# Start of a fused attention and feed-forward kernel: the constants' block dropped, x's first tile loaded and projected ahead of the second

## The chip, the cores and the metric

One Trainium2 chip; the same program runs on its 8 cores, each on one sequence of the batch of 8. The metric is device time in microseconds (us) of the slowest core, the median of several runs.

## The reference, cut to what matters

For each sequence x (2048 x 2048, float32): a layer norm, then multi-head attention with low-rank (latent) projections, then a second layer norm and a gated feed-forward layer with ternary weights, each with its residual. Only the first steps matter here:

```
n  = layernorm(x)                       # mean and variance of each row
cq = rmsnorm(n @ w_dq) * g_q            # 512 columns
kv = rmsnorm(n @ w_dkv) * g_kv          # 512 columns
kr = rope(n @ w_ukrope)                 # 64 columns
... heads, causal softmax, w_o, x + attention ...
... layernorm, sigmoid(x1) * x2, w3, residual ...
```

## The kernel before

The program is a row of blocks, with a barrier of all engines at the end of each: "init" (constants), "main" (projections, attention, output projection and second norm), "e0" and "ffn". Inside a block each engine has its own hand-written list of instructions, and semaphores order them.

**init (L215 to L232).** SP issues six loads: the identity for PE's transposes (idn_sb), the causal mask (mask_sb), the rope tables of the keys (ktc, kts) and the two gains (gq_sb, gkv_sb), and waits until all have landed (s_c at 96, 16 for each load). DVE sets onesr, the two epsilons in cst, and the two v buffers. Then comes the barrier.

**main, first stage.** x comes in 16 tiles of 128 rows (1 MB each), into three buffers xs. For tile t:

- SP: `xload` (L269) loads xs; from t = 3 on it waits for s_nm, the norm that frees the buffer. L291 issues tiles 0 to 2 at once, the loop at L293 the others, the query rope tables (cos_sb, sin_sb) behind tile 5, and `ltrans` (L282), a transposing DMA of the finished latents.
- POOL: L349 issues four loads of the projection weights wlat, cast from float32 to bfloat16 in flight, one for each quarter of the contraction.
- DVE: `stats` (L820), `norm` (L832, writes lt), `xevac` (L925, one half of the transposed tile out of PSUM), `post` (L845, gains and rope, writes tok). The list at L933 is stats(0), then for each t: stats(t+1), norm(t), post(t-2), xevac(t).
- ACT: `lnsqrt` (L721), `xevac` (L745, the other half), `rms` (L728). The list at L753 is lnsqrt(0), then for each t: lnsqrt(t+1), rms(t-2), xevac(t).
- PE: `xtrans` (L508) transposes lt in 16 pieces, `latents` (L527) projects: 16 contraction steps of three matmuls (512, 512 and 64 columns). L544 to L551: both of the first two tiles are transposed, and then each quarter of the weights is used for tile 0 and tile 1 as it lands. From tile 2 on (L552) the loop is xtrans(t+1), latents(t).

Each engine runs its list strictly in order. A DMA is spread over the core's 16 DMA engines; SP's transfers are on one queue (q1 in the profile, hardware) and POOL's on another (q0, software). The attention stage begins after all 16 tiles, the ffn block after the barrier behind main.

Of the kernel before, what the change touches and what calls it, by code (L numbers as in the profile page):

```python
# [101 lines left out]
def build():  # L102
# [109 lines left out]
    PP, PO = 6 * 512, 7 * 512  # L212

    s_c, s_i = sem("const"), sem("init")
    with nc.Block("init") as blk:  # L215
        @blk.sync
        def _(e):
            e.dma_start(idn_sb[:, :], idn_hbm.ap()).then_inc(s_c, 16)
            e.dma_start(mask_sb[:, :], mask_hbm.ap()).then_inc(s_c, 16)
            e.dma_start(ktc[:, :], kc_hbm.ap()).then_inc(s_c, 16)  # L220
            e.dma_start(kts[:, :], ks_hbm.ap()).then_inc(s_c, 16)
            e.dma_start(gq_sb[:, :], gq_hbm.ap()).then_inc(s_c, 16)
            e.dma_start(gkv_sb[:, :], gkv_hbm.ap()).then_inc(s_c, 16)
            e.wait_ge(s_c, 96)

        @blk.vector
        def _(e):
            e.memset(onesr[:, :], 1.0)
            e.memset(cst[:, 0:1], 1e-5)
            e.memset(cst[:, 1:2], 1e-6)  # L230
            for i in range(2):
                e.memset(vv[i][:, :], 1.0)  # L232

    s_x = [sem(f"x{i}") for i in range(3)]
    s_xp, s_xa, s_xv = sem("xp"), sem("xT_act"), sem("xT_dve")
# [30 lines left out]
    with nc.Block("main") as blk:  # L266
        @blk.sync
        def _(e):
            def xload(t):  # L269
                if t >= 3:  # L270
                    e.wait_ge(s_nm, t - 2)
                e.dma_start(xs[t % 3][:, :],
                            x_hbm.ap()[t * 128:(t + 1) * 128, :]
                            ).then_inc(s_x[t % 3], 16)

            def gload(c):
                if c >= 2:
                    e.wait_ge(s_ga, c - 1)
                e.dma_start(gb[c % 2][:, :], chunk_src(c)
                            ).then_inc(s_g[c % 2], 16)  # L280

            def ltrans(t):  # L282
                e.wait_ge(s_tok, t + 1)
                if t >= 4:
                    e.wait_ge(s_L[t % 4], 16 * (t // 4))
                e.dma_start_transpose(
                    L[:, :].rearrange("p (a b) -> p a b", b=2048)
                    [:, :, t * 128:(t + 1) * 128],
                    tok[t % 3][:, :]).then_inc(s_L[t % 4], 16)

            for t in range(3):  # L291
                xload(t)
            for t in range(NT):  # L293
                if t + 3 < NT:
                    xload(t + 3)
                if t == 2:
                    e.dma_start(cos_sb[:, :], qc_hbm.ap()).then_inc(s_cs, 16)
                    e.dma_start(sin_sb[:, :], qs_hbm.ap()).then_inc(s_cs, 16)
                if t >= 2:
                    ltrans(t - 2)  # L300
            ltrans(NT - 2)
            ltrans(NT - 1)

            for c in ATT_ABS.get(0, []) + ATT_ABS.get(1, []):
                gload(c)

            def xoload(n):
                t = TILES[n]
                if n >= 4:
                    e.wait_ge(s_xw[n % 4], 16 * (n // 4))  # L310
                e.dma_start(xo[n % 4][:, :],
                            x_hbm.ap()[t * 128:(t + 1) * 128, :]
                            ).then_inc(s_xo[n % 4], 16)

            for s in range(NS):
                e.wait_ge(s_eC, s + 1)
                if s >= 3:
                    e.wait_ge(s_pv, s - 2)
                e.dma_start_transpose(
                    PT[s % 3][:, :].rearrange("p (a b) -> p a b", b=128),  # L320
                    P[s % 3][:, :]).then_inc(s_pt[s % 3], 16)
                for c in ATT_ABS.get(s + 2, []):
                    gload(c)
                if s == 122:
                    e.wait_ge(s_sC, 120)
                    xoload(0)
                    e.wait_ge(s_pv, 120)
                    xoload(1)
            xoload(2)
            e.wait_ge(s_pv, 128)  # L330
            xoload(3)
            for c in OUT_ABS[0][0:2]:
                gload(c)
            out_c = [c for n in range(15) for c in OUT_ABS[n]][2:]
            for n in range(NT):
                t = TILES[n]
                for c in out_c[ABS_OUT * n:ABS_OUT * n + ABS_OUT]:
                    gload(c)
                e.wait_ge(s_ad, 4 * (n + 1))
                e.dma_start(xnew_hbm.ap()[t * 128:(t + 1) * 128, :],  # L340
                            xo[n % 4][:, :]).then_inc(s_xw[n % 4], 16)
                if n >= 1 and n + 3 < NT:
                    xoload(n + 3)
            for i in range(4):
                e.wait_ge(s_xw[i], 64)
# [103 lines left out]
        def _(e):  # L449
# [77 lines left out]
            def latents(t, k0, k1):  # L527
# [13 lines left out]
                if k1 == KC:  # L541
                    ins.then_inc(s_lat, 1)

            xtrans(0)  # L544
            xtrans(1)
            e.wait_ge(s_xa, 2)
            e.wait_ge(s_xv, 2)
            for q in range(4):
                e.wait_ge(s_wl[q], 16)
                for t in range(2):  # L550
                    latents(t, 4 * q, 4 * q + 4)  # L551
            xtrans(2)  # L552
            for t in range(2, NT):
# [152 lines left out]
        def _(e):  # L706
# [38 lines left out]
            def xevac(t):  # L745
                e.wait_ge(s_xp, 2 * t + 1)
                if t >= 3:
# [2 lines left out]
                             ps[:, PP:PP + 512].bitcast(BF16), AF.Copy  # L750
                             ).then_inc(s_xa, 1)

            lnsqrt(0)  # L753
            for t in range(NT + 2):
                if t + 1 < NT:
                    lnsqrt(t + 1)
                if t >= 2:
                    rms(t - 2)
                if t in (8, 12):
                    qk_group((t - 8) // 4)  # L760
                if t < NT:
                    xevac(t)
                for c in LAT_ABS.get(t, []):
                    absum(c)
# [54 lines left out]
        def _(e):  # L819
# [25 lines left out]
            def post(t):  # L845
                b0 = 1536 * (t % 2)
                c = 44 + 2 * (t % 2)
                k = tok[t % 3]
                e.wait_ge(s_rs, t + 1)
                r = 48 + 2 * (t % 2)  # L850
                e.reciprocal(stat[:, r:r + 2], stat[:, c:c + 2])
                if t >= 3:
                    e.wait_ge(s_L[(t - 3) % 4], 16 * ((t - 3) // 4 + 1))
                kr = ps[:, b0 + 1024:b0 + 1088].rearrange(
                    "p (a b) -> p a b", b=32)
                cb = ktc[:, t * 32:(t + 1) * 32].unsqueeze(1).to_broadcast(
                    [128, 2, 32])
                sb_ = kts[:, t * 32:(t + 1) * 32].unsqueeze(1).to_broadcast(
                    [128, 2, 32])
                k0 = 128 * (t % 2)  # L860
                t0 = krt[:, k0:k0 + 64].rearrange("p (a b) -> p a b", b=32)
                t1 = krt[:, k0 + 64:k0 + 128].rearrange("p (a b) -> p a b", b=32)
                e.tensor_tensor(t0, kr, cb, op=OP.mult)
                e.tensor_tensor(t1, kr, sb_, op=OP.mult)
                e.drain()
                for kind in range(2):
                    g = (gq_sb, gkv_sb)[kind]
                    e.scalar_tensor_tensor(
                        k[:, kind * 512:(kind + 1) * 512],
                        ps[:, b0 + kind * 512:b0 + (kind + 1) * 512],  # L870
                        stat[:, r + kind:r + kind + 1], g[:, :],
                        op0=OP.mult, op1=OP.mult)
                kd = k[:, 1024:1152].rearrange("p (a b) -> p a b", b=64)
                e.tensor_tensor(
                    kd[:, :, 0:32],
                    krt[:, k0:k0 + 32].unsqueeze(1).to_broadcast([128, 2, 32]),
                    krt[:, k0 + 96:k0 + 128].unsqueeze(1).to_broadcast([128, 2, 32]),
                    op=OP.subtract)
                e.tensor_tensor(
                    kd[:, :, 32:64],  # L880
                    krt[:, k0 + 32:k0 + 64].unsqueeze(1)
                    .to_broadcast([128, 2, 32]),
                    krt[:, k0 + 64:k0 + 96].unsqueeze(1).to_broadcast([128, 2, 32]),
                    op=OP.add).then_inc(s_tok, 1)
# [40 lines left out]
            def xevac(t):  # L925
                e.wait_ge(s_xp, 2 * t + 2)
                if t >= 3:
                    e.wait_ge(s_lat, t - 2)
                e.tensor_copy(xT[t % 3][:, 1024:2048],
                              ps[:, PO:PO + 512].bitcast(BF16)  # L930
                              ).then_inc(s_xv, 1)

            stats(0)  # L933
            for t in range(NT + 2):
                if t + 1 < NT:
                    stats(t + 1)
                if t < NT:
# [491 lines left out]
```

## Time and profile before

| what | us |
|---|---|
| median of 3 runs, slowest core | 3264.71 (3254.36, 3264.71, 3267.96) |
| the profiled execution: span of its slowest core, core 1 (first to last instruction) | 3250.6 |
| spans of the 8 cores | 3231.0 to 3250.6 |
| busy in the span: PE / ACT / DVE | 2916.4 / 1754.1 / 1334.7 |

The profiled execution's own time is given as its span alone; that lies 14.1 us under the median of the runs, which also hold what comes before the first and after the last instruction. All rows are of core 1, in us from the start of its span. An instruction's "idle before" names what released it. A packet is one row of a transfer as the profile counts it; a queue's share is the time that its packets took, as a share of all 16 engines over the stretch.

### The profile page before, as it was taken

How to read it: one execution, taken by the hardware profiler on the slowest of the kernel's cores; microseconds unless marked ns; L12 is line 12 of the kernel's file. 1: busy time of each engine (PE TensorE's matmuls, PEld its weight loads, DVE VectorE, ACT ScalarE, POOL GpSimd, SP SyncE). 2: the span in 40 equal slices, each digit the busy share in tenths (PEclk: the TensorE clock that was granted, in tenths of full speed). 3: DMA queues.
4: the chain of work that ended last, by engine and by line, in shares of the span. 5: the costliest groups of instructions: out<-in, count | busy, mean ns of one | idle time of the engine just before them, and what ended most of it. 6: DMA issues, size and time to landing. Idle time of an engine off the chain costs nothing.

```text
span 3250.6 us, 44345 instructions; the slowest of 8 cores (3231.0 to 3250.6 us)
## 1 busy us (share of the span) xinstructions
PE 2916.4 (90%) x16514; PEld 1414.6 (44%) x16514; DVE 1334.7 (41%) x1859; ACT 1754.1 (54%) x1650; POOL 257.2 (8%) x302
## 2 busy tenths in 40 slices
PE   4878898898866777769999999999999999999999
PEld 2444454454433433334444444444444444444444
DVE  4647777776642323334444432222222222222222
ACT  1226666666542333356666666555566666665553
POOL 0012222222200000000000000111100000000110
PEclk9989999999977888889999999999999999999999
DMA  9519999999897777768877774666644444444663
GB/s 217 125 42 162 185 181 178 182 180 182 176 147 164 229 212 222 210 216 259 250 240 238 258 175 157 217 214 207 220 164 153 147 154 156 151 149 154 207 206 118
DMA packets 401937, 601.50 MB, mean 185 GB/s; under 512 B 313904, under 2 KB 313904, under 8 KB 361024
## 3 DMA queue, kind: packets, MB, share of 16 engines
q1 hardware_dynamic: 385664, 544.86, 60.9%
q0 software_dynamic: 16064, 53.82, 8.1%
q8 instruction: 136, 2.23, 0.3%
q14 instruction: 73, 0.60, 0.1%
HBM read 509.21 MB, written 33.55 MB: 167 GB/s over the span
## 4 chain that ended last, share of the span: by engine, by line
PE 56%; DMA 0%; ACT 0%; issue 0%; POOL 0%; DVE 0%; POOLq 0%; DVEq 0%; ACTq 0%
PE ps L1305 37%; PE ps L1327 19%; DMA stg<-w_p 0%; POOL y L1187 0%; ACT wq L1210 0%; ACT Bs L1214 0%; ACT L1210 0%; DVE wq L1231 0%; DVE BB L1242 0%; POOLq L1186 0%; DVEq L1239 0%; DVEq L1230 0%; POOLq L1190 0%; ACTq L1205 0%
## 5 line engine op out<-in xcount | busy, mean ns | idle before, releaser
L1305 PE MATMUL ps<-BB,wq 128*128 128x512 bf16 x5632 | 1217.6, 379 | 14.0 <-DVE wq L1231 14.0
L1305 PEld LDWEIGHTS ps<-BB,wq 128*128 128x128 bf16 x5632 | 551.4, 98 | 679.6 <-issue 16.3
L1231 DVE TENSOR_TENSOR wq<-wq,Bs 128x2048 bf16<-128x2048 bf16 x264 | 323.5, 1225 | 1203.0 <-ACT Bs L1214 1203.0
L1210 ACT ACTIVATE wq<-stg,tcol 128x2048 bf16<-128x2048 f32 x264 | 527.8, 1999 | 469.1 <-PE ps L1327 252.9
L1327 PE MATMUL ps<-wq,h_sb 128*128 128x512 bf16 x2816 | 608.1, 379 | 0.0
L1214 ACT ACTIVATE Bs<-stg,tcol 128x2048 bf16<-128x2048 f32 x264 | 524.6, 1987 | 0.0
L1327 PEld LDWEIGHTS ps<-wq,h_sb 128*128 128x128 bf16 x2816 | 275.5, 98 | 332.3
L709 ACT ACTIVATE gb<-gb 128x1024 f32<-128x1024 f32 x180 | 191.2, 1062 | 239.0 <-DMA gb<-w_p 238.9
L777 ACT ACTIVATE P<-ps,stat 128x1024 bf16<-128x1024 f32 x128 | 142.5, 1113 | 243.4 <-DVE stat L990 243.4
L684 PE MATMUL ps<-wo,ot 128*128 128x512 bf16 x1024 | 244.5, 400 | 0.0
L575 PE MATMUL ps<-kn,qn 128*128 128x512 bf16 (+3 forms) x640 | 189.1, 362 | 54.9 <-ACT kn L716 28.4
L1199 ACT ACTIVATE dump<-ps 128x1024 f32<-128x1024 f32 x88 | 89.9, 1021 | 229.3 <-PE ps L1305 229.3
L984 DVE TENSOR_REDUCE stat<-ps 128x1 f32<-128x1024 f32 x128 | 156.8, 1225 | 69.5 <-PE ps L580 64.5
L486 PE MATMUL ps<-L,wh 128*128 128x512 bf16 x512 | 144.5, 408 | 18.4 <-DVE rt L902 18.4
L684 PEld LDWEIGHTS ps<-wo,ot 128*128 128x128 bf16 x1024 | 104.5, 103 | 127.0 <-issue 24.1
L580 PE MATMUL ps<-L,qr 64*128 64x512 bf16 (+3 forms) x640 | 143.2, 366 | 0.0
L993 DVE TENSOR_REDUCE stat<-ps 128x1 f32<-128x128 f32 (+7 forms) x128 | 96.9, 757 | 80.5 <-PE ps L586 79.5
L605 PE MATMUL ps<-v,PT 128*128 128x129 bf16 x576 | 57.8, 230 | 78.6 <-DMA PT<-P 77.4
L783 ACT ACTIVATE P<-ps,stat 128x128 bf16<-128x128 f32 (+7 forms) x128 | 94.8, 741 | 60.3 <-DVE stat L993 60.3
L614 PEld LDWEIGHTS ps<-v,PT 128*128 128x128 bf16 x1600 | 109.5, 102 | 30.7 <-issue 4.9
L1225 DVE TENSOR_TENSOR h_sb<-dump,ps 128x1024 bf16<-128x1024 f32 x88 | 107.1, 1217 | 38.2 <-PE ps L1305 38.2
L1187 POOL DMA_DIRECT2D y<-BB x64 | 34.5, 540 | 1089.5 <-DVE BB L1242 1083.9
(94 smaller groups left out, 2238.7 us busy)
## 6 DMA issues: line engine op xcount, KB each, us to landing
stg<-w_p SPq DMA_DIRECT2D x264, 1024.0 KB, 5.2
gb<-w_p SPq DMA_DIRECT2D x264, 512.0 KB, 5.1
xs<-x SPq DMA_DIRECT2D x16, 1024.0 KB, 6.7
xo<-x SPq DMA_DIRECT2D x16, 1024.0 KB, 11.9
x_new<-xo SPq DMA_DIRECT2D x16, 1024.0 KB, 8.6
BB<-x_new POOLq DMA_DIRECT2D x64, 256.0 KB, 8.0
y<-BB POOLq DMA_DIRECT2D x64, 256.0 KB, 5.9
wo<-w_o POOLq DMA_DIRECT2D x16, 512.0 KB, 8.4
```

The source lines that it names most:

```text
L486: ins = e.matmul(ps[:, c0:c0 + 512], w[:, kc * 384 + lo_ * 128:kc * 384 + lo_ * 128 + 128], L[:, c:c + 512], start=(kc == 0), stop=(kc == 3))
L575: e.matmul(ps[:, o:o + n], qn[hp][:, q0:q0 + 128], kn[hp][:, c:c + n], start=True, stop=False)
L580: ins = e.matmul(ps[:, o:o + n], qr[hp][r:r + 64, q0:q0 + 128], L[r:r + 64, 8 * 2048 + c:8 * 2048 + c + n], start=False, stop=not (diag an ...
L684: ins = e.matmul(ps[:, q * 512:(q + 1) * 512], ot[n % 3][:, kc * 128:(kc + 1) * 128], wo[kc][:, q * 512:(q + 1) * 512], start=(kc == 0), s ...
L709: e.activation(gb[c % 2][:, :], gb[c % 2][:, :], AF.Abs, accum_out=gpart[:, c:c + 1]).then_inc(s_ga, 1)
L777: e.activation(p[:, off:off + 1024], ps[:, 0:1024], AF.Exp, bias=bias).then_inc(s_eA, 1)
L984: e.reduce_max(stat[:, x:x + 1], ps[:, 0:1024], axis=AX.X, negate=True)
L1210: e.activation(wq[j % NWQ][:, :], stg[j % NSTG][:, :], AF.Sign, bias=tcol[:, 3 + m:4 + m])
L1214: e.activation(Bs[:, :], stg[j % NSTG][:, :], AF.Sign, bias=tcol[:, m:m + 1]).then_inc(s_sgn, 1)
L1231: e.tensor_tensor(wq[i % NWQ][:, :], wq[i % NWQ][:, :], Bs[:, :], op=OP.add).then_inc(s_wq, 1)
L1305: ins = e.matmul(px(m, c)[:, hf * 512:(hf + 1) * 512] .rearrange("p (a b) -> p a b", b=128), w[:, kc * 128:(kc + 1) * 128], BT[:, t0 // 12 ...
L1327: ins = e.matmul(pu(tl), h_sb[:, c * FT + tl * 128: c * FT + (tl + 1) * 128], w[:, ci * 512:(ci + 1) * 512], start=(c == 0), stop=(c == HC ...
```

## The change

The block "init" is gone, and its barrier with it. Its loads stand in SP's list of "main" among the first three tiles of x, its memsets at the head of DVE's list. PE waits for all six constants (s_c at 96) ahead of its first transpose, and DVE ahead of post(0); ACT waits for the epsilons (s_i). DVE and ACT take tile 0 through its xevac before they begin tile 1's stats and square root; PE transposes tile 1 only after the first quarter of tile 0's projection.

```diff
--- before.py
+++ after.py
@@ -212,24 +212,6 @@
     PP, PO = 6 * 512, 7 * 512
 
     s_c, s_i = sem("const"), sem("init")
-    with nc.Block("init") as blk:
-        @blk.sync
-        def _(e):
-            e.dma_start(idn_sb[:, :], idn_hbm.ap()).then_inc(s_c, 16)
-            e.dma_start(mask_sb[:, :], mask_hbm.ap()).then_inc(s_c, 16)
-            e.dma_start(ktc[:, :], kc_hbm.ap()).then_inc(s_c, 16)
-            e.dma_start(kts[:, :], ks_hbm.ap()).then_inc(s_c, 16)
-            e.dma_start(gq_sb[:, :], gq_hbm.ap()).then_inc(s_c, 16)
-            e.dma_start(gkv_sb[:, :], gkv_hbm.ap()).then_inc(s_c, 16)
-            e.wait_ge(s_c, 96)
-
-        @blk.vector
-        def _(e):
-            e.memset(onesr[:, :], 1.0)
-            e.memset(cst[:, 0:1], 1e-5)
-            e.memset(cst[:, 1:2], 1e-6)
-            for i in range(2):
-                e.memset(vv[i][:, :], 1.0)
 
     s_x = [sem(f"x{i}") for i in range(3)]
     s_xp, s_xa, s_xv = sem("xp"), sem("xT_act"), sem("xT_dve")
@@ -288,8 +270,15 @@
                     [:, :, t * 128:(t + 1) * 128],
                     tok[t % 3][:, :]).then_inc(s_L[t % 4], 16)
 
-            for t in range(3):
-                xload(t)
+            xload(0)
+            e.dma_start(idn_sb[:, :], idn_hbm.ap()).then_inc(s_c, 16)
+            xload(1)
+            e.dma_start(ktc[:, :], kc_hbm.ap()).then_inc(s_c, 16)
+            e.dma_start(kts[:, :], ks_hbm.ap()).then_inc(s_c, 16)
+            xload(2)
+            e.dma_start(gq_sb[:, :], gq_hbm.ap()).then_inc(s_c, 16)
+            e.dma_start(gkv_sb[:, :], gkv_hbm.ap()).then_inc(s_c, 16)
+            e.dma_start(mask_sb[:, :], mask_hbm.ap()).then_inc(s_c, 16)
             for t in range(NT):
                 if t + 3 < NT:
                     xload(t + 3)
@@ -541,13 +530,16 @@
                 if k1 == KC:
                     ins.then_inc(s_lat, 1)
 
+            e.wait_ge(s_c, 96)
             xtrans(0)
-            xtrans(1)
-            e.wait_ge(s_xa, 2)
-            e.wait_ge(s_xv, 2)
             for q in range(4):
                 e.wait_ge(s_wl[q], 16)
                 for t in range(2):
+                    if q == 0:
+                        if t == 1:
+                            xtrans(1)
+                        e.wait_ge(s_xa, t + 1)
+                        e.wait_ge(s_xv, t + 1)
                     latents(t, 4 * q, 4 * q + 4)
             xtrans(2)
             for t in range(2, NT):
@@ -750,15 +742,18 @@
                              ps[:, PP:PP + 512].bitcast(BF16), AF.Copy
                              ).then_inc(s_xa, 1)
 
+            e.wait_ge(s_i, 1)
             lnsqrt(0)
             for t in range(NT + 2):
+                if t == 0:
+                    xevac(0)
                 if t + 1 < NT:
                     lnsqrt(t + 1)
                 if t >= 2:
                     rms(t - 2)
                 if t in (8, 12):
                     qk_group((t - 8) // 4)
-                if t < NT:
+                if 1 <= t < NT:
                     xevac(t)
                 for c in LAT_ABS.get(t, []):
                     absum(c)
@@ -847,6 +842,8 @@
                 c = 44 + 2 * (t % 2)
                 k = tok[t % 3]
                 e.wait_ge(s_rs, t + 1)
+                if t == 0:
+                    e.wait_ge(s_c, 96)
                 r = 48 + 2 * (t % 2)
                 e.reciprocal(stat[:, r:r + 2], stat[:, c:c + 2])
                 if t >= 3:
@@ -930,8 +927,16 @@
                               ps[:, PO:PO + 512].bitcast(BF16)
                               ).then_inc(s_xv, 1)
 
+            e.memset(cst[:, 0:1], 1e-5)
+            e.memset(cst[:, 1:2], 1e-6).then_inc(s_i, 1)
+            e.memset(onesr[:, :], 1.0)
+            for i in range(2):
+                e.memset(vv[i][:, :], 1.0)
             stats(0)
-            for t in range(NT + 2):
+            norm(0)
+            xevac(0)
+            stats(1)
+            for t in range(1, NT + 2):
                 if t + 1 < NT:
                     stats(t + 1)
                 if t < NT:
```

## Rows read from the trace of the kernel before

**Rows 1.** Chain of work that ended last, first pieces: start us, us, what
```profile
1404.86 0.06 issue
1404.92 6.69 DMA stg<-w_p
```

**Rows 2.** Stretches of core 1: length, busy us by engine, granted clock, DMA share, GB/s
```profile
0.00:10.00 10.00, 0.00 (x0) 0.00 (x0) 3.77 (x5) 0.00 (x0) 0.45 (x5) 1.00 0.43 111
...
20.00:30.00 10.00, 0.00 (x0) 0.00 (x0) 3.56 (x7) 0.29 (x1) 0.00 (x0) 1.00 1.02 214
...
50.00:60.00 10.00, 9.44 (x63) 4.52 (x62) 1.05 (x1) 0.00 (x0) 0.00 (x0) 1.00 0.99 269
```

**Rows 3.** Timeline of DVE: start us, us, line, operation [idle before, releaser]
```profile
3.90 1.79 DVE L232 MEMSET v<- 128x2080 bf16 x1 [0.38 <-issue]
15.02 2.47 DVE L824 BATCH_NORM_STATS2 stat<-xs 128x6 f32<-128x512 f32 x4 [9.33 <-DMA xs<-x]
...
26.28 2.47 DVE L824 BATCH_NORM_STATS2 stat<-xs 128x6 f32<-128x512 f32 x4 [8.45 <-DMA xs<-x]
...
29.20 1.35 DVE L840 TENSOR_SCALAR lt<-xs,stat 128x2048 bf16<-128x2048 f32 x1
32.67 0.69 DVE L929 COPY xT<-ps 128x1024 bf16<-128x1024 bf16 x1 [2.12 <-PE ps L521]
36.46 2.47 DVE L824 BATCH_NORM_STATS2 stat<-xs 128x6 f32<-128x512 f32 x4 [3.10 <-DMA xs<-x]
39.01 0.26 DVE L829 BATCH_NORM_AGGREGATE stat<-stat 128x2 f32<-128x24 f32 x1
39.19 0.10 DVE L836 RECIPROCAL stat<-stat 128x1 f32<-128x1 f32 x1
39.38 1.34 DVE L840 TENSOR_SCALAR lt<-xs,stat 128x2048 bf16<-128x2048 f32 x1
42.95 0.69 DVE L929 COPY xT<-ps 128x1024 bf16<-128x1024 bf16 x1 [2.23 <-PE ps L521]
```

**Rows 4.** Timeline of PE, the same columns
```profile
30.70 1.87 PE L521 MATMUL ps<-idn_sb,lt 128*128 128x128 bf16 x16 [30.70 <-DVE lt L840]
40.98 1.86 PE L521 MATMUL ps<-idn_sb,lt 128*128 128x128 bf16 x16 [8.42 <-DVE lt L840]
43.89 0.58 PE L532 MATMUL ps<-wlat,xT 128*128 128x512 bf16 x1 [1.05 <-DVE xT L929]
...
48.40 0.61 PE L532 MATMUL ps<-wlat,xT 128*128 128x512 bf16 x1
49.30 0.56 PE L532 MATMUL ps<-wlat,xT 128*128 128x512 bf16 x1
49.94 0.38 PE L532 MATMUL ps<-wlat,xT 128*128 128x512 bf16 x1
50.40 0.38 PE L532 MATMUL ps<-wlat,xT 128*128 128x512 bf16 x1
...
58.51 0.38 PE L532 MATMUL ps<-wlat,xT 128*128 128x512 bf16 x1 [0.56 <-DMA wlat<-w_lat]
...
62.19 1.06 PE L521 MATMUL ps<-idn_sb,lt 128*128 128x128 bf16 x16
69.55 1.86 PE L521 MATMUL ps<-idn_sb,lt 128*128 128x128 bf16 x16 [6.30 <-DVE lt L840]
```

**Rows 5.** Timeline of SP's and POOL's issues, the same columns
```profile
1.06 0.39 SPq L218 DMA_DIRECT2D idn_sb<-idn  x1
9.24 31.89 SPq L272 DMA_DIRECT2D xs<-x  x5
9.76 2.29 POOL L350 DMA_DIRECT2D wlat<-w_lat  x4 [9.05 <-POOLq L215]
...
51.12 0.33 SPq L272 DMA_DIRECT2D xs<-x  x1
```

**Rows 6.** DMA queues, 0 to 9.2 us: packets, MB, share of 16 engines
```profile
q1 hardware_dynamic: 864, 1.11, 47.0%
```

**Rows 7.** DMA queues, 9.2 to 58.5 us
```profile
q0 software_dynamic: 576, 4.46, 58.5%
q1 hardware_dynamic: 853, 6.28, 39.9%
```

**Rows 8.** DMA queues, 15 to 26 us (wlat beside x)
```profile
q0 software_dynamic: 129, 1.07, 68.4%
q1 hardware_dynamic: 129, 0.93, 29.0%
```

**Rows 9.** DMA queues, 71 to 72 us (head weights beside a transposing DMA)
```profile
q1 hardware_dynamic: 76, 0.02, 14.3%
q0 software_dynamic: 74, 0.18, 101.4%
```

**Rows 10.** DMA queues, 3115 to 3116 us (rows of x_new beside weights)
```profile
q1 hardware_dynamic: 39, 0.32, 77.9%
q0 software_dynamic: 35, 0.10, 24.8%
```

**Rows 11.** Stretches of core 1, the columns of rows 2
```profile
69.00:70.00 1.00, 0.45 (x5) 0.48 (x6) 0.44 (x3) 0.69 (x3) 0.00 (x0) 0.50 1.06 163
...
73.00:74.00 1.00, 1.00 (x7) 0.47 (x6) 1.00 (x3) 0.00 (x0) 0.00 (x0) 0.72 1.25 145
```

## The prediction

> **What bounds the kernel now.** I read the chain of waits first. It goes back only to 1404.9 us [rows 1]: the barrier ahead of the ffn block cuts it, so for the start I need the timelines. Nothing behind the first tiles has slack that could swallow a shift there: from tile 2 on PE, DVE and ACT hand each other one tile at a time (PE stands idle 6.30 us for DVE's lt ahead of 69.55, [rows 4]), then come the attention and the barrier. I therefore take a shift of the first stage as a shift of the end.
>
> Next the stretches [rows 2]. In the first 10 us the 16 DMA engines are 0.43 busy; from there to 60 us they are full (1.02, 0.99). So the beginning is bound by transfers, and its time is the work on the DMA queues, not the order in which engines are told to begin.
>
> Then the timelines. In DVE's, xs tiles 0 and 2 are waited for and their stats start at 15.02 and 36.46 [rows 3]; x1's in between, at 26.28. The row to look at is 36.46: norm(1) stands behind stats(2) in DVE's list, so tile 1 is normed at 39.38 only because x2 has just landed. In PE's [rows 4], tile 0 is transposed at 30.70, tile 1 at 40.98, projections begin at 43.89, the last quarter of wlat is waited for by 0.56 us at 58.51, and tile 1's projection is done at 62.19, where xtrans(2) begins. That 62.19 is the mark against which I count.
>
> **The change, part by part.**
>
> *Block and barrier removed.* SP's first load of x is issued at 9.24, its first constant at 1.06 [rows 5]. x0 takes constant 1's place: 8.2 us earlier. It lands 15.02 - 9.24 = 5.8 us after its issue, so at 6.8 us. POOL's first wlat issue follows SP's by 0.5 us and comes 8.2 us earlier too.
>
> *Memsets at the head of DVE's list.* They end at 5.7 us today [rows 3]; x0 lands at 6.8, which hides them. Without that cover they would cost their 4.5 us. ACT's wait for the epsilons is over by 1.4 us. DVE's new wait ahead of post(0) is for something PE has waited for long before: nothing.
>
> *Constants moved among x's tiles.* This is the costly part. SP's queue now holds x0, idn, x1, ktc, kts, x2, gq, gkv, mask, x3. PE's new wait asks for all six constants, not for the identity alone, so PE's first transpose waits for the mask, which is behind x2. What does SP's queue get while wlat runs on the other queue? While x and wlat compete, the two queues move packet for packet: 129 against 129 [rows 8]. That holds where sizes differ: 35 against 39 packets with 0.10 MB against 0.32 [rows 10], 74 against 76 with 0.18 against 0.02 [rows 9]. So a 2 KB row of a constant has to wait for a whole row of wlat, as an 8 KB row of x does. Each DMA has 144 packets (864 / 6, [rows 6]), wlat 576 [rows 7]: wlat's four loads are through after four DMAs of SP's queue (idn, x1, ktc, kts), and x2 and the rest of the constants run alone behind. So the mask lands when all of this work is done, whatever the order in it.
>
> That work, in time of all 16 engines: wlat 58.5% of 49.3 us = 28.8 us [rows 7]; x1 and x2, at 144 packets of the 853 that took 39.9% of 49.3 us, 3.3 us each = 6.6; the constants 47.0% of 9.2 us = 4.3 [rows 6]. Sum 39.8 us, from 6.8 (wlat's packets come some 4 us after their issue, so x0 has the engines to itself, as today) to 46.6; 98.5% instead of full engines adds 0.6. PE starts 0.15 us after its release [rows 3, 4]. PE's first transpose: **S = 47.4 us**, against 30.70.
>
> *From S on.* The transposed tile is out of PSUM 2.7 us later (30.70 to 33.36, [rows 3, 4]); latents(0) on the first quarter runs from S + 2.9. DVE's list is what is late next: xevac(0), which waits for PE, now stands ahead of stats(1), so stats(1), stats(2) and norm(1) are all queued behind PE's wait. stats takes 2.7 us (36.46 to 39.19), stats with norm 4.3 (36.46 to 40.72): lt(1) is ready at S + 2.7 + 2.7 + 4.3 = S + 9.7; xtrans(1) 0.26 later, its evacuation 2.7, the first matmul 0.25: latents(1) begins at S + 12.8. Behind it stand 28 steps (4 of tile 1, 24 of the other three quarters; wlat is through at about 41: 6.8 + 28.8 + 3.3 for x1 + 2.3 for ktc, kts and idn). A step is 0.46 us at full rate (49.94 to 50.40) and 0.90 at half (48.40 to 49.30, [rows 4]): 12.9 us at full rate, end at S + 25.7.
>
> *The clock.* Today six steps (43.89 to 49.30) run at half rate. After the 6.3 us in which PE stood idle until 69.55, the granted clock is 0.50, that is 1.2 GHz, at 69 to 70, and it is rising within 73 to 74 [rows 4, 11]. In the changed order PE works for 3.7 us, stands idle for 3.3 and works again, so between none and six of the 28 steps run at half rate: 0 to 2.7 us. Neither end has a row that is nearer, and I take the middle, 1.3. The Trainium skill (TensorE: Matmul & The Clock Gate, Part 1: The HAM clock gate) has the engine's clock at 1.2 GHz by default and after idleness; by that rule alone the upper end, 2.7, would stand. The trace's stretch at 69 us agrees with the fall after idleness, and leaves open whether a gap of 3.3 us is enough.
>
> *x3, x4, x5 and behind.* x3 follows the mask and is there long before stats(3). x4 waits for norm(1) and is issued at S + 9.7 = 57; it is needed at stats(4), some 20 us later. x5, cos_sb and sin_sb follow norm(2), about 11 us ahead of the mark, as today (51.12, [rows 5], against 62.19). At the mark every engine has done what it has done today, so I carry the shift through.
>
> **Sum.** Mark at 47.4 + 25.7 + 1.3 = 74.4, against 62.2: +12.2 us. On the profiled span 3250.6 that gives 3262.8; the runs' median lies 14.1 us above that span, and 3264.7 + 12.2 = **3277 us**, 0.37% slower. About 0.5% (16.3 us) is what a measurement of this kernel can tell from no change, so this is "same" by that bound. Its bounds: S from 46.6 to 48.2, clock 0 to 2.7: +10.1 to +14.4.
>
> **Rivals.**
>
> 1. *Not slower.* A turn of SP's queue takes several of its small packets, so that constants pass quickly. The mask then lands in the thirties or earlier, and the last quarter of wlat bounds: 58.5 today, 8.2 earlier, 4.3 later for the constants, 54.6; with 3.7 us of steps behind it (58.51 to 62.19) the mark is at 58.3, **-3.9 us, 3261**. It decides once S falls under some 35 (62.2 - 25.7 - 1.3). For it: the barrier's 8 us are really gone. Against: three stretches with one packet for one [rows 8 to 10], one of them with rows of 0.3 KB. Chance 0.09. The Trainium skill (DMA: Bandwidth & Descriptors, Queues, rings and completion order) says that an engine drains a whole packet, typically 9 to 17 descriptors, before it turns to the other queue. Read with one wlat row as such a packet, that is this rival; the trace's even counts speak against that reading.
> 2. *Shares by bytes.* x and wlat get equal MB in rows 8 as well. A constant of 0.26 MB then costs a quarter of x's 10.2 us beside wlat (26.28 to 36.46, [rows 3]): x2 at 36.5 - 8.2 = 28.3, the constants 4 x 2.6 + 0.6 more, S = 39.4 with PE's 0.15, mark at 66.4: **+4, 3269**. Against: rows 9 and 10. Chance 0.13.
> 3. *Slower by more than the bound.* PE's clock stays at 1.2 GHz beyond the six steps: each further step costs 0.45 us, and from nine beyond the forecast's 1.3 us on the mark is at 78.5, **3281 or more**. For it: the idle gap is new, and steps come in two bursts. Against: in both places of rows 4 and 11 full rate returns within 4 to 5.4 us of work. Chance 0.12.
>
> That PE begins earlier, as the change's order has it, is excluded by its wait for all of s_c unless rival 1 holds.
>
> **How the numbers follow.** Forecast 0.66, rivals 0.09, 0.13, 0.12. The three runs shown spread over 13.6 us, so a median moves by some 5 us: of the forecast's +10 to +14 about a fifth is measured above 16.3, with most of rival 3; faster by 16.3 us has no mechanism here, and only the spread gives it a little. Faster 0.05, same 0.69, slower 0.26. The range leaves out most of rivals 1 and 3 and adds the spread: 3263 to 3286.
>
> **What the next profile would show.** The first load of x issued near 1 us and x0's stats near 7: right for the first part. PE's first transpose near 47 with the wait put down to a constant's DMA, and wlat landed near 41: right for the queues; near 39 rival 2, under 35 rival 1. stats(1) and stats(2) back to back behind xevac(0), xtrans(1) about 10 us behind xtrans(0), xtrans(2) near 74: right for the chain. If xtrans(2) is that late and the end isn't, the shift was swallowed later, and I was wrong in taking the stages as rigid.

## The result and the profile after

The ratio of the changed kernel's time to that of the kernel before is 1.0053, with a 95% interval of 1.0032 to 1.0075: 17 us slower, 10 to 24.5. The forecast was 12 us. In some executions of this program some cores run at a lower clock; the ratio leaves such executions out, but the profiled ones of the changed kernel (span 3432.7 us), e3 and e6 have such cores, so of these the other cores are read. Core 1 of the changed kernel, shown here, takes 0.46 us for a full-rate step, as before.

PE's timeline of the changed kernel, core 1, answers to [rows 4]:

```profile
47.78 1.86 PE L510 MATMUL ps<-idn_sb,lt 128*128 128x128 bf16 x16 [47.78 <-DMA mask_sb<-maskd]
50.58 0.58 PE L521 MATMUL ps<-wlat,xT 128*128 128x512 bf16 x1 [0.94 <-DVE xT L926]
51.46 0.61 PE L521 MATMUL ps<-wlat,xT 128*128 128x512 bf16 x1
...
57.52 1.87 PE L510 MATMUL ps<-idn_sb,lt 128*128 128x128 bf16 x16 [3.15 <-DVE lt L835]
60.33 0.58 PE L521 MATMUL ps<-wlat,xT 128*128 128x512 bf16 x1 [0.94 <-DVE xT L926]
...
64.83 0.61 PE L521 MATMUL ps<-wlat,xT 128*128 128x512 bf16 x1
...
65.66 0.38 PE L521 MATMUL ps<-wlat,xT 128*128 128x512 bf16 x1
...
66.12 0.38 PE L521 MATMUL ps<-wlat,xT 128*128 128x512 bf16 x1
...
75.80 1.06 PE L510 MATMUL ps<-idn_sb,lt 128*128 128x128 bf16 x16
83.61 1.86 PE L510 MATMUL ps<-idn_sb,lt 128*128 128x128 bf16 x16 [6.76 <-DVE lt L835]
```

PE's first instruction begins at 47.78, not at 30.70, and what it waited for is the mask, the last of the six constants. Tile 1's transpose follows 9.74 us later, the 28 remaining steps begin at 60.33, and the mark, xtrans(2), is at 75.80 instead of 62.19.

DVE's timeline answers to [rows 3]:

```profile
3.95 1.79 DVE L934 MEMSET v<- 128x2080 bf16 x1 [0.38 <-issue]
8.18 2.47 DVE L819 BATCH_NORM_STATS2 stat<-xs 128x6 f32<-128x512 f32 x4 [2.44 <-DMA xs<-x]
...
13.00 1.35 DVE L835 TENSOR_SCALAR lt<-xs,stat 128x2048 bf16<-128x2048 f32 x1
49.75 0.69 DVE L926 COPY xT<-ps 128x1024 bf16<-128x1024 bf16 x1 [35.40 <-PE ps L510]
50.36 2.46 DVE L819 BATCH_NORM_STATS2 stat<-xs 128x6 f32<-128x512 f32 x4
...
53.07 2.41 DVE L819 BATCH_NORM_STATS2 stat<-xs 128x6 f32<-128x512 f32 x4
...
55.92 1.34 DVE L835 TENSOR_SCALAR lt<-xs,stat 128x2048 bf16<-128x2048 f32 x1
```

Tile 0 is normed by 14.4, 16 us earlier than before. Then DVE stands idle for 35.40 us, released by PE, and does the stats of tiles 1 and 2 back to back, without a wait for xs: both tiles are there, x1 since 20.0 and x2 since 45.1. What the early x0 brought lies unused behind PE's wait.

The DMA queues of the changed kernel, 26 to 32 us, when constants lie beside wlat (packets, MB, share of 16 engines), answer to [rows 8]:

```profile
q0 software_dynamic: 116, 0.94, 91.6%
q1 hardware_dynamic: 116, 0.22, 12.1%
```

Again one packet for one. The constants' queue moves 0.22 MB in 6 us, as its rows are a quarter as long as those of x.

Single cores differ by some 4 us, and the ends of whole runs by more. So here and below I compare medians over the cores whose full-rate step is 0.46 us in the first stage, as in the kernel before: 0, 1, 4 and 5 of the changed kernel (the other four take 0.56 us; over all eight its mark would be 74.4), all but 4 and 5 of e3, 2 to 5 of e6, and all eight of the others. The marks are of the first stage: S is PE's first transpose, the mark is xtrans(2) on PE, and the last column is DVE's first instruction of post for the sixteenth tile. The names of the experiments are told below.

| kernel | S | xtrans(1) | mark | mark against before | last tile |
|---|---|---|---|---|---|
| before | 31.0 | 41.0 | 62.8 | | 219.9 |
| changed | 46.5 | 56.2 | 73.7 | +10.9 | 232.8 |
| e4, the engines' order alone | 21.2 | 40.0 | 61.7 | -1.1 | 219.0 |
| e3, without the engines' order | 46.4 | 53.5 | 73.0 | +10.2 | |
| e1, PE waits for the identity alone | 13.9 | 48.4 | 66.3 | +3.5 | 225.6 |
| e2, constants first | 45.9 | 55.7 | 73.5 | +10.7 | 232.8 |
| e8, the same, four of them as one load | 34.2 | 52.0 | 69.9 | +7.1 | 229.1 |
| e5, e1 with constants behind x2 | 14.3 | 35.1 | 55.0 | -7.8 | 216.3 |
| e6, e5 with norm(1) ahead of stats(2) | 14.1 | 25.2 | 49.5 | -13.3 | |
| e7, e6 with x3 ahead of the constants | 13.8 | 25.2 | 51.4 | -11.4 | 213.6 |

### The profile page after: what moved, and what is told of

It reads as the page before. It is cut to its first block, busy times and chain, and to the rows that moved or that the text cites. A ratio compares the mean times of both kernels' runs of the same rounds, so it can differ in the third digit from the quotient of the medians.

```text
span 3432.7 us, 44338 instructions; the slowest of 8 cores (3302.1 to 3432.7 us)
## 1 busy us (share of the span) xinstructions
PE 3095.5 (90%) x16514; PEld 1455.6 (42%) x16514; DVE 1337.2 (39%) x1859; ACT 1755.5 (51%) x1650; POOL 257.3 (7%) x302
## 4 chain that ended last, share of the span: by engine, by line
PE 58%; DMA 0%; ACT 0%; issue 0%; POOL 0%; DVE 0%; POOLq 0%; DVEq 0%; ACTq 0%
PE ps L1310 39%; PE ps L1332 19%; DMA stg<-w_p 0%; POOL y L1192 0%; ACT wq L1215 0%; ACT Bs L1219 0%; ACT L1215 0%; DVE wq L1236 0%; DVE BB L1247 0%; POOLq L1191 0%; DVEq L1244 0%; DVEq L1235 0%; POOLq L1195 0%; ACTq L1210 0%
## 5 line engine op out<-in xcount | busy, mean ns | idle before, releaser
L1310 PE MATMUL ps<-BB,wq 128*128 128x512 bf16 x5632 | 1332.3, 404 | 13.6 <-DVE wq L1236 13.6
L1310 PEld LDWEIGHTS ps<-BB,wq 128*128 128x128 bf16 x5632 | 578.2, 103 | 767.1 <-issue 392.8
L1332 PE MATMUL ps<-wq,h_sb 128*128 128x512 bf16 x2816 | 673.9, 408 | 0.0
L1332 PEld LDWEIGHTS ps<-wq,h_sb 128*128 128x128 bf16 x2816 | 290.9, 103 | 382.6 <-issue 216.5
```

The costliest lines, as they stand in the source:

```text
L1310: ins = e.matmul(px(m, c)[:, hf * 512:(hf + 1) * 512] .rearrange("p (a b) -> p a b", b=128), w[:, kc * 128:(kc + 1) * 128], BT[:, t0 // 12 ...
L1332: ins = e.matmul(pu(tl), h_sb[:, c * FT + tl * 128: c * FT + (tl + 1) * 128], w[:, ci * 512:(ci + 1) * 512], start=(c == 0), stop=(c == HC ...
```

## The experiments

Theory: the changed kernel is slower because constants that share the DMA engines with wlat cost a turn for each row, and PE waits for the last of them. Rivals: shares by bytes; and that the new order of the engines' lists does the harm. Single times are given beside one run of the kernel before; with cores that end 30 us apart they can't decide between a few us, which the marks can.

**The engines' order, alone and undone.** e4 is the kernel before, block and barrier included, with the new lists of PE, ACT and DVE. e3 is the changed kernel with the old lists, here PE's and ACT's (DVE's likewise):

```diff
             xtrans(0)
+            xtrans(1)
+            e.wait_ge(s_xa, 2)
+            e.wait_ge(s_xv, 2)
...
-                    if q == 0:
-                        if t == 1:
-                            xtrans(1)
-                        e.wait_ge(s_xa, t + 1)
-                        e.wait_ge(s_xv, t + 1)
...
-                if t == 0:
-                    xevac(0)
```

> The kernel before, with its constants' block and barrier, but with the changed order of tiles 0 and 1 on PE, DVE and ACT. Theory Q: tile 0 is transposed near 20 instead of 31 and its first quarter projected when wlat's first quarter lands (28 us), but the last quarter of wlat lands near 58.5 as before, and 3.7 us of steps follow: mark 62 to 63.5, as before. Rival: projecting tile 0 early takes 4 steps off the end (2 to 4 us): mark 59 to 61.

> The changed kernel with SP's list and PE's wait as they are, but PE, DVE and ACT take tiles 0 and 1 in the order of before (both transposed first; stats(1) ahead of norm(0)). Theory Q: the first transpose stays at 46 to 47, lt(1) comes about 2.7 us sooner after it because stats(1) is done by then, and 32 steps stand behind xtrans(1): mark 26 to 29 us after the first transpose, 72 to 75, within 2 us of the changed kernel. So the engines' order is worth next to nothing. Rival: the new order of DVE is what costs, and the old one gives back 5 us or more: mark under 70.

e4's mark is 1.1 earlier than before (time 3265.4 beside 3264.6), and e3's 0.7 earlier than the changed kernel's (3284.4 beside 3264.6). e4's 61.7 lies between the two ranges expected of it (62 to 63.5 and 59 to 61); e3's 73.0 lies where Theory Q had it. PE's timeline of e4, core 1:

```profile
21.34 1.86 PE L521 MATMUL ps<-idn_sb,lt 128*128 128x128 bf16 x16 [21.34 <-DVE lt L844]
...
27.36 0.58 PE L532 MATMUL ps<-wlat,xT 128*128 128x512 bf16 x1 [4.17 <-DMA wlat<-w_lat]
...
53.23 0.38 PE L532 MATMUL ps<-wlat,xT 128*128 128x512 bf16 x1
...
57.12 0.58 PE L532 MATMUL ps<-wlat,xT 128*128 128x512 bf16 x1 [3.27 <-DMA wlat<-w_lat]
58.00 0.61 PE L532 MATMUL ps<-wlat,xT 128*128 128x512 bf16 x1
```

PE begins 9 us sooner and is done with more of the work, but the last quarter of wlat ends the stage as it does today; its wait has only grown from 0.56 to 3.27 us. That quarter lands at a median of 56.9 us, against 59.0 before. The mark gains only half of that, as behind the longer wait some steps run at half rate: on core 1 the first matmul of a step takes 0.38 us ahead of it and 0.58 and 0.61 behind it. So the order by itself does neither harm nor much good, about 1 us either way, and the 10.9 us come from the loads and the wait.

**PE waits for the identity alone (e1).** The identity gets a semaphore of its own:

```diff
-            e.dma_start(idn_sb[:, :], idn_hbm.ap()).then_inc(s_c, 16)
+            e.dma_start(idn_sb[:, :], idn_hbm.ap()).then_inc(s_id, 16)
...
-            e.wait_ge(s_c, 96)
+            e.wait_ge(s_id, 16)
             xtrans(0)
```

> The changed kernel, but the identity has a semaphore of its own and PE's first transpose waits for that alone; the other five constants are waited for ahead of post(0). The mark is the start of xtrans(2) on PE, median of the 8 cores: 62.8 us before, 74.4 us after the change. Theory Q (work on the DMA queues, then DVE's list): the first transpose falls to about 14 us, but norm(1) still stands behind stats(2), and x2 lands behind x1, ktc and kts at 42 to 43; lt(1) at 47.5, latents(1) from 50.4, 28 steps behind it: mark 63 to 66, that is still not ahead of before. Theory P (PE's wait is the whole loss, and without it the barrier's 8 us are gained): mark 56 or less.

S falls to 13.9, the mark only to 66.3, just above the 63 to 66 expected and far from Theory P's 56: 7.4 of the 10.9 us were PE's wait. DVE's and then PE's timeline, core 1, show where the other 3.5 are:

```profile
19.79 2.47 DVE L819 BATCH_NORM_STATS2 stat<-xs 128x6 f32<-128x512 f32 x4 [4.20 <-DMA xs<-x]
...
43.64 2.47 DVE L819 BATCH_NORM_STATS2 stat<-xs 128x6 f32<-128x512 f32 x4 [21.04 <-DMA xs<-x]
...
46.56 1.35 DVE L835 TENSOR_SCALAR lt<-xs,stat 128x2048 bf16<-128x2048 f32 x1
```

```profile
12.93 1.86 PE L510 MATMUL ps<-idn_sb,lt 128*128 128x128 bf16 x16 [12.93 <-DVE lt L835]
...
48.16 1.86 PE L510 MATMUL ps<-idn_sb,lt 128*128 128x128 bf16 x16 [24.51 <-DVE lt L835]
```

Now x2 is late: DVE waits 21.04 us for it, since ktc and kts stand ahead of it in SP's queue, and norm(1) stands behind stats(2). Time 3277.3 beside 3264.6.

**All constants first, and four of them as one load (e2, e8).** To tell turns from bytes, e2 moves the six constants ahead of x0, x1 and x2, still without a barrier. e8 is e2 with ktc, kts, gq and gkv put side by side as one load, whose rows are 8 KB instead of 2 KB: the same bytes in a quarter of the packets.

```diff
-            e.dma_start(ktc[:, :], kc_hbm.ap()).then_inc(s_c, 16)
-            e.dma_start(kts[:, :], ks_hbm.ap()).then_inc(s_c, 16)
-            e.dma_start(gq_sb[:, :], gq_hbm.ap()).then_inc(s_c, 16)
-            e.dma_start(gkv_sb[:, :], gkv_hbm.ap()).then_inc(s_c, 16)
+            e.dma_start(kall[:, :], kall_hbm.ap()).then_inc(s_c, 16)
             xload(0)
```

> The changed kernel, but SP issues all six constants first and then x0, x1, x2, as before the change, without the barrier. Theory Q (packet for packet): wlat's packets begin near 6 us, when two of the constants (18 packets on each engine) are still in the queue; each then waits for a wlat row of 0.8 us, so x0 begins only near 22 and lands near 34; x1 and x2 land at 45 and 49, norm(1) at 53, mark 68 to 72, 5 to 9 us behind before. Theory B (shares by bytes): the constants cost their 4 us and no more, x0 lands at 12 and x2 at 33, the last quarter of wlat at 50, mark 53 to 55, 8 to 10 us ahead of before.

> The kernel of e2 (constants ahead of x0, no barrier) with ktc, kts, gq and gkv side by side in one input tensor and one load of 128 rows of 8 KB: the same 1 MB for the same place in the queue, but 9 packets on each engine instead of 36. Theory Q (a packet for a packet): the constants hold SP's queue for 9 turns of 1.2 us instead of 27 to 36 of 0.9, so x0 lands near 25 (stats(0) starts at 39.6 in e2), and the first transpose is near 32 instead of 46. x1 and x2 still share with wlat, and x2 lands near 47, so xtrans(2) is at 68 to 71 (73.5 in e2). Theory B (shares by bytes): the bytes are the same, stats(0) starts at 38 to 41 again.

Of each kernel, core 2, DVE's wait for x0 and the two queues while the constants pass, first e2 (12 to 20 us), then e8 (16 to 22 us):

```profile
39.33 2.47 DVE L819 BATCH_NORM_STATS2 stat<-xs 128x6 f32<-128x512 f32 x4 [33.60 <-DMA xs<-x]
```

```profile
q0 software_dynamic: 157, 1.18, 91.2%
q1 hardware_dynamic: 156, 0.28, 12.0%
```

```profile
27.79 2.47 DVE L813 BATCH_NORM_STATS2 stat<-xs 128x6 f32<-128x512 f32 x4 [22.05 <-DMA xs<-x]
```

```profile
q0 software_dynamic: 79, 0.66, 70.3%
q1 hardware_dynamic: 78, 0.61, 30.1%
```

In both kernels one packet meets one packet, with 0.28 MB against 1.18 in the one and 0.61 against 0.66 in the other. The same bytes ahead of x0 let its stats start at a median of 39.6 us in 2 KB rows and at 27.8 in 8 KB rows, a little behind the 25 expected. That is what turns say, and shares by bytes fall: they expected 38 us or more of e8. Times 3280.1 beside 3264.6, and 3277.8 beside 3269.1.

The size in e2 was missed: x0 was expected near 34, the mark at 68 to 72, and it came at 39.6 and 73.5. I had let wlat's packets begin near 6 us, as in the changed kernel. The queues of e2, core 2, 0 to 3 us:

```profile
q0 software_dynamic: 6, 0.05, 27.7%
q1 hardware_dynamic: 280, 0.06, 9.6%
```

With POOL's issue at 1.58, wlat is on the wire from 3 us on, so that more of the constants' rows had to share. This also tells what the barrier was worth: with it the constants had the engines to themselves, 1.11 MB by 9.2 us [rows 6]; without it the same loads hold x0 back until 39.6.

**Constants behind x (e5, e6, e7).** If rows that share cost turns, and if DVE waits for x2, the five constants that only post(0) needs belong behind x2. e5 does that to e1. e6 also takes tile 1 through norm and xevac ahead of stats(2), on DVE and ACT. e7 also puts x3 ahead of the constants (below SP's list of e7, then DVE's of e6 and e7):

```diff
             xload(1)
+            xload(2)
+            xload(3)
             e.dma_start(ktc[:, :], kc_hbm.ap()).then_inc(s_c, 16)
             e.dma_start(kts[:, :], ks_hbm.ap()).then_inc(s_c, 16)
-            xload(2)
...
             stats(1)
+            norm(1)
+            xevac(1)
+            stats(2)
+            norm(2)
```

> The kernel of e1 with the five other constants behind x2 in SP's list (x0, identity, x1, x2, ktc, kts, gq, gkv, mask). Two marks, medians of the 8 cores: the start of xtrans(2) on PE (62.8 before, 74.4 changed, 66.3 in e1) and the start of post(0) on DVE (63.0, 74.7, 66.9). Theory Q: x2 no longer waits behind 18 packets of constants on each engine and lands near 31 instead of 43; norm(1) at 35, latents(1) from 38 and done by 51 to 54. x3 is now the late one: behind the mask it lands near 49, stats(3) stands ahead of norm(2) on DVE, so xtrans(2) and post(0) come near 54, 9 us ahead of before. Theory P (constants in the queue don't matter, only PE's wait does): no change against e1, 66.

> The kernel of e5 with norm(1) and xevac(1) ahead of stats(2), norm(2) ahead of stats(3) on DVE, and ACT's list to match (rms(0) ahead of lnsqrt(3)). Theory Q: tile 1 is normed from x1's landing (20) at 24; both tiles' steps then follow wlat's quarters, whose last lands near 43, with 3.7 us of steps at full rate and 7.3 at half rate behind it: xtrans(2) at 47 to 50; post(0) behind stats(3), which waits for x3 near 49: 52 to 53. So 10 to 11 us ahead of before at post(0), and a time 10 us under before (ratio 0.997, about 0.4% at most): a version that beats both, by less than single runs spread. If what comes later swallows such a shift, the ratio is 1.000.

> The kernel of e6 with x3 ahead of the five constants in SP's list. Theory Q: x3 has 9 turns beside wlat, so wlat's last quarter lands 3 us later, near 46, and xtrans(2) at 50 to 54; stats(3) is done by then, the constants land near 50, and post(0) starts at 51 to 53, within 2 us of e6. Time as e6, ratio to before 0.997.

All three marks came within 1 us of what was expected: 55.0, 49.5 and 51.4. In DVE's timeline of e5, core 2, x2 is there at 30.61 instead of 43.64, and now the constants are what makes x3 late:

```profile
30.61 2.47 DVE L819 BATCH_NORM_STATS2 stat<-xs 128x6 f32<-128x512 f32 x4 [8.14 <-DMA xs<-x]
...
50.52 2.47 DVE L819 BATCH_NORM_STATS2 stat<-xs 128x6 f32<-128x512 f32 x4 [12.72 <-DMA xs<-x]
```

e5 took 3273.9 us in one run, inside the spread of the kernel before on that chip, which reaches from 3259 to 3291. For e6 there is one time of 3252.8 and no ratio: its worth in time stays open. e7 has 0.9976 of the time before, interval 0.9956 to 0.9995: 8 us faster, less than the 0.5% at which the prediction would call a change, but the one version here whose interval lies under the kernel before. It gives part of its gain back: post(0) is 10.9 us earlier than before, the last tile's post only 6.3. SP's timeline of the kernel before and of e7, core 2, and one row of e7's DVE:

```profile
65.72 2.73 SPq L286 DMA_TRANSPOSE L<-tok  x1
...
73.21 3.37 SPq L286 DMA_TRANSPOSE L<-tok  x1
```

```profile
53.93 10.35 SPq L268 DMA_TRANSPOSE L<-tok  x1
...
65.55 7.15 SPq L268 DMA_TRANSPOSE L<-tok  x1
72.79 0.53 SPq L254 DMA_DIRECT2D xs<-x  x1
...
95.15 1.30 SPq L268 DMA_TRANSPOSE L<-tok  x1
```

```profile
76.59 2.47 DVE L822 BATCH_NORM_STATS2 stat<-xs 128x6 f32<-128x512 f32 x4 [2.40 <-DMA xs<-x]
```

Rope tables, head weights and transposes meet in 53 to 75 us, as they do in the kernel before in 62 to 80, and the DMA engines are as full (a share of 1.07, and 1.09 before). But at 53.93 three loads of SP's own queue are still on their way (x5, cos_sb, sin_sb), and at 65.72 in the kernel before only one (sin_sb). Issuing a transposing DMA takes SP 10.35 and 7.15 us there, against 2.73 and 3.37 before and 1.30 later; the load of x behind it goes out late, and DVE waits 2.40 us for it. That the loads ahead of it in the queue are what holds the issue was not tried.

## Why the prediction was right, and where a step missed

- **The barrier's 8 us, x0, the memsets: right.** x0's stats start at a median of 7.3 (forecast x0 at 6.8), the memsets end at 5.7 ahead of it.
- **PE's first transpose: right, 0.9 us too late.** Forecast 47.4, measured 46.5 (45.3 to 47.8 on the cores). The sum of the queues' work held and its order did not: I had wlat through after idn, x1, ktc and kts, and x2 alone behind. The identity landed at 8.8 us on core 1, mostly ahead of wlat's first packets, so x2 still shared with wlat: x1, ktc, kts and x2 each land 0.2 us behind one quarter of it (20.0, 28.6, 35.6 and 45.1), and the last quarter landed at 44.9 there instead of 41. Since the engines are full either way (0.99 from 6 to 42 us), PE waits for the same total.
- **Packet for packet: right**, in the changed kernel, e2 and e8. Rivals 1 (S under 35) and 2 (S at 39.4) are out.
- **The chain from S: right.** xtrans(1) was to come 10 us behind S and came 9.7; latents(1) 12.8 and came 12.55 on core 1.
- **The clock: mis-sized.** I took 1.3 us, the middle. The six steps from 60.33 to 65.66 took 5.33 us instead of 6 x 0.46, a loss of 2.6; on the other cores three to seven steps were slow, and on the four cores read here the loss is 1.5 to 3.0 us, median 2.4. On core 0, where tile 1's transpose begins at 56.05 and its first steps at 58.66, the stretches show it (length, busy us by engine, granted clock, DMA share, GB/s):

```profile
54.00:57.40 3.40, 1.34 (x15) 1.38 (x16) 1.64 (x4) 0.74 (x2) 0.00 (x0) 0.84 0.28 39
57.40:60.20 2.80, 1.86 (x8) 0.68 (x7) 2.38 (x4) 0.58 (x1) 0.00 (x0) 0.50 0.78 328
64.00:66.00 2.00, 2.00 (x15) 1.01 (x14) 0.00 (x0) 0.00 (x0) 0.00 (x0) 1.00 0.73 303
```

  0.50 is 1.2 GHz, and 1.00 is 2.4 GHz, which the steps have again from 63.15 on, after the transposes and five slow steps. So the upper end was the nearer one. The Trainium skill (TensorE: Matmul & The Clock Gate, Part 1: The HAM clock gate) has the engine at 1.2 GHz by default and after idleness, and that gave the upper end; the trace agrees, as PE's first steps on core 0, after 46 us without work and the transposes, take 0.88 to 0.91 us. Those steps stand ahead of the idle 3.15 us, so the engine was slow before that gap too (the granted clock reads 1.00 in 48 to 56 us there, against the step times), and this trace does not show what the gap by itself does. e4 does, in its rows above: full-rate steps ahead of an idle 3.27 us, half-rate steps behind it.
- **DVE's wait ahead of post(0): taken as nothing, 0.47 us or more later than before.** From the end of ACT's last statistic to DVE's first instruction of post(0) it is 0.10 us before and in e4, and 0.57 to 0.60 on every core of e1, e2, e3, e5, e7, e8 and the changed kernel. The first two lack the wait but also keep the block, so its cause stays open (see the end). It lies behind the mark and on the way of all that follows.
- **The mark: 74.4 forecast, 73.7 measured** (73.6 to 75.8 on the four cores, mean 74.2). Here luck helped, as the errors nearly cancel: S 0.9 earlier, the chain 0.25 shorter, the clock 1.1 longer.
- **Rigid stages: nearly.** The changed kernel's post(0) is 11.4 us later than before and the last tile's post 12.9. From post(0) to that last post the changed kernel, e1, e2 and e8 take 1.5 to 1.7 us longer than the kernel before, but e4 only 0.6 and e3 0.4 (cores 0, 1, 6 and 7), so neither the new order nor the missing block brings this alone; why, these runs don't tell. A gain is carried through less fully: in e7 it is 10.9 at post(0) and 6.3 at the last tile, as loads of x come late (above).
- **The size and the chances.** The measured 17 us lies inside the range and, at 0.53%, just above the 0.5% that parts "same" from "slower"; the interval, 10 to 24.5, holds the first stage's 10.9 to 12.9 and the forecast 12.2. Whether the 4 us beyond are real or spread, these runs don't tell. Rival 3, a clock that stays at 1.2 GHz, did not come: full rate is back at 65.66.

So the 10.9 us at the mark are made of three pieces, taken in this order. The barrier's removal with the new order of the engines, the constants behind x2 and PE waiting for the identity alone, brings the mark 7.8 us forward (e5); the order alone gave about 1 us with the block in place (e4). Constants ahead of x2 put it 11.3 us back (e1 against e5), and PE's wait for six constants, of which it uses one, another 7.4 (the changed kernel against e1).

## What to carry to other kernels

When a start-up barrier goes, ask what it had kept apart: here it let 1.1 MB of small rows pass alone, and without it each row took a turn with an 8 KB row of the weights. So order the loads by first use, give what is needed first a semaphore of its own, put small rows behind large ones or pack them into long rows, and follow which load is late next. While full queues bound this stage, the engines' order moved the mark by about 1 us (e3, e4) and the place of the loads by 11 (e5 against e1); once the loads stood right, the order was worth 5.5 us more (e6 against e5).

## What the runs showed of the hardware that was not expected

- The software queue's first packet comes later where x0 lies on the other queue. POOL issued wlat at 1.6 us in e2, e8 and the changed kernel. In e2 and e8, with the short rows of the identity and the mask first on the other queue, wlat's first packet runs at 2.9 to 3.2 us on all cores; in the changed kernel at 5.3 to 6.1, while x0's rows pass. That x0's rows hold it back was not tried by itself.
- A transposing DMA can hold the issuing engine for 10.35 us, against 2.73 in the kernel before with the engines as full, and 1.30 later.
- In the kernels with a second wait ahead of post(0), on a semaphore that has long been reached, DVE begins 0.47 us or more later than in those without. A delay of 0.35 us like it shows at the post of the eleventh tile in e1, core 1 (8.62 us behind the one before, against 8.27 in the kernel before), where no wait was added, and likewise in e2, e3, e5, e8 and the changed kernel, but not in e4, which keeps the block. So the wait need not be the cause of either; that stays open.
